# Cross-attention on eight cores: first queries laid out by copies, weight splits reordered, other fill around key scores, last sums on two engines

## The diff under test

The DMAs for the queries of the first batch row are replaced by twelve copies, six on ScalarE and six on VectorE, and GpSimd waits for those. The later key weights are split ahead of the queries; the low part of the second half of the value weights is made on GpSimd, not VectorE, under a semaphore of its own. VectorE takes the first maximum, and ScalarE copies its row, ahead of a key eviction. In blocks 2 to 14, and in part in the first, the fill around the key scores of units 0 and 1 is two steps before them, one between their pieces and none after them (it was one, one, one). In the last block GpSimd sums units 0 and 1 in four additions each, VectorE sums units 2 and 3, adds up the first output tile ahead of the third maximum, and inverts its deviation ahead of the last `normalise`. The core of the diff:

```diff
             sp.wait_ge(mask_loaded, 32)
             for j in range(NJ):
                 load_keys(0, j)
-            sp.wait_ge(q_lo_ready, NG)
-            load_queries(0)
...
             project_k(1, 1)
             turn_max(0)
-            project_k(1, 2, range(0, 1))
+            project_k(1, 2, range(0, 2))
             score_keys(0, 0)
             score_keys(0, 1)
-            project_k(1, 2, range(1, 2))
+            project_k(1, 2, range(2, 3))
             score_keys(0, 2)
             score_rows(1)
-            project_k(1, 2, range(2, 4))
-            project_v(1, 0, 4)
+            project_k(1, 2, range(3, 4))
+            project_v(1, 0, 5)
             turn_max(1)
-            project_v(1, 4, 6)
+            project_v(1, 5, 7)
...
                 score_rows(u)
                 project_k(t, 0)
                 turn_max(u)
-                project_k(t, 1, range(0, 1))
+                project_k(t, 1, range(0, 2))
                 score_keys(u, 0)
                 score_keys(u, 1)
-                project_k(t, 1, range(1, 2))
+                project_k(t, 1, range(2, 3))
                 score_keys(u, 2)
-                project_k(t, 1, range(2, 3))
 
...
             evict_k_hi(0, 2)
+            split_wk_hi(1)
             evict_v(0, 1)
             for g in range(NG):
                 act.wait_ge(q_raw_ready, g + 1)
                 nc.scalar.copy(q_nat[:, 0, g], q_raw[:, g].rearrange("p (b l) -> p b l", b=B)).then_inc(q_hi_ready, 1)
-            split_wk_hi(1)
+            act.wait_ge(q_hi_ready, NG)
+            for j in range(NJ):
+                nc.scalar.copy(q32[0:32, :, j], q_nat[32 * j:32 * j + 32, 0, :, 0].bitcast(F32)).then_inc(q32_set_act, 1)
+            for j in range(2):
+                nc.scalar.copy(q32[32:64, :, j], q_nat[32 * j:32 * j + 32, 0, :, 0].bitcast(F32)).then_inc(q32_set_act, 1)
+            evict_v(0, 2)
             split_wv_hi(1)
-            evict_v(0, 2)
 
 
             act.wait_ge(wk_lo_ready, 2)
-            act.wait_ge(wv_lo_ready, 2)
+            act.wait_ge(wv_lo_last_ready, 1)
             evict_k_hi(1, 0)
+            evict_max(0)
             evict_k_hi(1, 1)
-            evict_max(0)
             exps(0)
...
             evict_k_lo(0, 2)
+            split_wk_lo(1)
             for g in range(NG):
...
-            split_wk_lo(1)
-            split_wv_lo(1)
+            for j in range(2, NJ):
+                nc.vector.tensor_copy(q32[32:64, :, j], q_nat[32 * j:32 * j + 32, 0, :, 0].bitcast(F32)).then_inc(
+                    q32_set_dve, 1)
+            dve.wait_ge(q_lo_ready, NG)
+            for j in range(NJ):
+                nc.vector.tensor_copy(q32[64:96, :, j], q_nat[32 * j:32 * j + 32, 1, :, 0].bitcast(F32)).then_inc(
+                    q32_set_dve, 1)
+            row_max(0)
             evict_k_lo(1, 0)
             evict_k_lo(1, 1)
-            row_max(0)
             row_max(1)
             evict_k_lo(1, 2)
             chunk_sum(0)
...
-            u = LAST * NJ
-            row_max(u)
-            chunk_sum(u - 1)
-            row_max(u + 1)
-            chunk_sum(u)
-            row_max(u + 2)
-            normalise(LAST - 1)
-            chunk_sum(u + 1)
-            row_max(u + 3)
...
+            u = LAST * NJ
+            row_max(u)
+            chunk_sum(u - 1)
+            row_max(u + 1)
             tile_sum(0)
+            row_max(u + 2)
+            normalise(LAST - 1)
+            row_max(u + 3)
             chunk_sum(u + 2)
             for i in range(NSH):
                 part_sum(u + 3, i)
-            normalise(LAST)
             root_inverse(0)
             dve.wait_ge(rstd_ready, 1)
             nc.vector.scalar_tensor_tensor(
                 out=nmean[0:TR, :], in0=mv[0:TR, 0, 0:1], scalar=-1.0, in1=rstd[0:TR, 0:1],
                 op0=ALU.mult, op1=ALU.mult).then_inc(nmean_ready, 1)
+            normalise(LAST)
             tile_sum(1)
...
             query_blocks(0)
+            pool.wait_ge(wv_hi_ready, 2)
+            nc.gpsimd.tensor_tensor(wv_lo[:, 1], wv_raw[:, 1], wv_hi[:, 1].bitcast(F32),
+                                    ALU.subtract).then_inc(wv_lo_last_ready, 1)
...
+            tree = v_sb[0:SC, 0:6, 0:PW]
+            for j in range(2):
+                u = LAST * NJ + j
+                part = p_ring[0:SC, u % NPR]
+                pool.wait_ge(exp_done, (u + 1) * NSH)
+                if j == 0:
+                    pool.wait_ge(pv_done, LAST - 1)
+                else:
+                    pool.wait_ge(tail_sum_ready, j)
+                nc.gpsimd.tensor_tensor(tree, part[:, 0:6], part[:, 6:12], ALU.add).then_inc(tree_step, 1)
+                pool.wait_ge(tree_step, 3 * j + 1)
+                nc.gpsimd.tensor_tensor(tree[:, 0:3], tree[:, 0:3], tree[:, 3:6], ALU.add).then_inc(tree_step, 1)
+                pool.wait_ge(tree_step, 3 * j + 2)
+                nc.gpsimd.tensor_tensor(tree[:, 0], tree[:, 0], tree[:, 1], ALU.add).then_inc(tree_step, 1)
+                pool.wait_ge(tree_step, 3 * j + 3)
+                nc.gpsimd.tensor_tensor(p_sum[0:SC, LAST % 2, j], tree[:, 0], tree[:, 2],
+                                        ALU.add).then_inc(tail_sum_ready, 1)
```

More of the change, by code:

```diff
@@ L142, in build_program @@
         q32_loaded = sem("q32_loaded")
+        q32_set_act = sem("q32_set_act")
+        q32_set_dve = sem("q32_set_dve")
         wo_loaded = sem("wo_loaded")
@@ L154, in build_program @@
         wv_lo_ready = sem("wv_lo_ready")
+        wv_lo_last_ready = sem("wv_lo_last_ready")
         c_hi_ready = sem("c_hi_ready")
@@ L177, in build_program @@
         sum_ready = sem("sum_ready")
+        tree_step = sem("tree_step")
+        tail_sum_ready = sem("tail_sum_ready")
         pv_done = sem("pv_done")
@@ L236, in load_queries @@
             def load_queries(b):
-                if b:
-                    sp.wait_ge(qt_ready, b * NG)
+                sp.wait_ge(qt_ready, b * NG)
                 for j in range(NJ):
@@ L305, in _ @@
                     sp.dma_start(bo_out[:, :], bo.partition_broadcast(P)).then_inc(wo_loaded, 16)
-                    sp.wait_ge(q32_loaded, B * 12 * 16)
+                    sp.wait_ge(q32_loaded, (B - 1) * 12 * 16)
                     sp.dma_start(y[0:TR], x_rows.rearrange("(i p) n -> p i n", p=TR)).then_inc(x_in, 16)
@@ L354, in project_v @@
                     if step % 8 == 0:
-                        if t in (0, 2) and n == 0:
-                            pe.wait_ge(wv_lo_ready, t // 2 + 1)
+                        if t == 0 and n == 0:
+                            pe.wait_ge(wv_lo_ready, 1)
+                        if t == 2 and n == 0:
+                            pe.wait_ge(wv_lo_last_ready, 1)
                         if bank_taken(t, "v", n):
@@ L438, in denominators @@
                     for i in range(NSH):
-                        pe.wait_ge(sum_ready, t * NJ + 4 + i)
+                        pe.wait_ge(sum_ready, t * NJ + 2 + i)
                         mm = nc.tensor.matmul(
@@ L443, in denominators @@
                             start=(i == 0), stop=(i == NSH - 1), skip_group_check=True)
-                pe.wait_ge(sum_ready, t * NJ + 3 if t == LAST else (t + 1) * NJ)
+                if t == LAST:
+                    pe.wait_ge(sum_ready, t * NJ + 1)
+                    pe.wait_ge(tail_sum_ready, 2)
+                else:
+                    pe.wait_ge(sum_ready, (t + 1) * NJ)
                 for j in range(NJ - 1 if t == LAST else NJ):
@@ L478, in _ @@
             turn_max(0)
-            project_k(1, 2, range(0, 1))
+            project_k(1, 2, range(0, 2))
             score_keys(0, 0)
             score_keys(0, 1)
-            project_k(1, 2, range(1, 2))
+            project_k(1, 2, range(2, 3))
             score_keys(0, 2)
             score_rows(1)
-            project_k(1, 2, range(2, 4))
-            project_v(1, 0, 4)
+            project_k(1, 2, range(3, 4))
+            project_v(1, 0, 5)
             turn_max(1)
-            project_v(1, 4, 6)
+            project_v(1, 5, 7)
             score_keys(1, 0)
             score_keys(1, 1)
-            project_v(1, 6, 7)
+            project_v(1, 7, 8)
             score_keys(1, 2)
             score_rows(2)
-            project_v(1, 7, 13)
+            project_v(1, 8, 14)
             turn_max(2)
-            project_v(1, 13, 15)
+            project_v(1, 14, 16)
             score_keys(2, 0)
             score_keys(2, 1)
-            project_v(1, 15, 16)
+            project_v(1, 16, 17)
             score_keys(2, 2)
             score_rows(3)
-            project_v(1, 16, 21)
+            project_v(1, 17, 22)
             turn_max(3)
-            project_v(1, 21, 23)
+            project_v(1, 22, 23)
             score_keys(3, 0)
@@ L526, in _ @@
                 turn_max(u + 1)
-                project_k(t, 2, range(0, 1))
+                project_k(t, 2, range(0, 2))
                 score_keys(u + 1, 0)
                 score_keys(u + 1, 1)
-                project_k(t, 2, range(1, 2))
```

(12 more changed lines are left out.)

## What the kernel has to compute

```python
# x (32, 56, 512), ctx (32, 1500, 512), mask (32, 1500); H = 512, 32 heads of 16
Q = (x @ Wq.T + bq).reshape(B, 56, 32, 16)
K = (ctx @ Wk.T + bk).reshape(B, 1500, 32, 16)
V = (ctx @ Wv.T + bv).reshape(B, 1500, 32, 16)
scores = einsum('blhd,bvhd->bhlv', Q, K) / sqrt(16)
scores = where(mask != 0, scores, -inf)
attn = softmax(scores, axis=-1)
a = einsum('bhlv,bvhd->blhd', attn, V).reshape(B, 56, 512) @ Wo.T + bo
y = x + a
out = (y - mean(y)) / sqrt(var(y) + 1e-5) * ln_g + ln_b
```

## Where the time went without the edit

| | before |
|---|---|
| time, median of 3 runs | 522.13 us (521.26 to 524.61) |
| profiled execution | 522.18 us, span 520.4 us on core 2 (others 515.1 to 519.2) |
| busy share: TensorE, VectorE, ScalarE, GpSimd | 92%, 71%, 39%, 13% |
| chain that ended last, by engine | PE 78%, DVE 8%, DMA 7%, issue 3%, SPq 2%, ACT 1% |
| VectorE has the queries' last low part at | 38.28 us |
| ScalarE and VectorE split the later key weights | from 37.39 (1.47 us) and 38.90 (1.76 us) |
| last exponential of the kernel ends at | 507.2 us |

### One profiled run, no edit

The page is one execution under the profiler, slowest core; times in us unless marked ns, Lnnn a source line. Parts: engine busy times, 40 slices in busy tenths (PEclk is TensorE's granted clock), DMA queues, the critical chain, the costliest instruction groups (busy, mean ns, idle before and its releaser), DMA issues.

```text
span 520.4 us, 10528 instructions; the slowest of 8 cores (515.1 to 520.4 us)
## 1 busy us (share of the span) xinstructions
PE 479.3 (92%) x4468; PEld 424.2 (82%) x4468; DVE 368.7 (71%) x402; ACT 201.5 (39%) x390; POOL 68.7 (13%) x45
## 2 busy tenths in 40 slices
PE   0893799999989999999999999999999999999992
PEld 0792588898969889898979898998889798988771
DVE  2522268778766787878787677878787778779686
ACT  4431124335633333335643334345533343343332
POOL 4301000003330000003330000004410000020001
PEclk9998679999979999999999999999999999999997
DMA  7975244074711817074714734174807662525301
GB/s 210 234 201 106 96 82 98 2 172 114 176 41 39 224 46 170 3 170 114 175 46 99 201 71 107 37 158 107 203 3 155 183 134 46 120 59 121 80 1 35
DMA packets 22206, 57.79 MB, mean 111 GB/s; under 512 B 11080, under 2 KB 11208, under 8 KB 21904
## 3 DMA queue, kind: packets, MB, share of 16 engines
q1 hardware_dynamic: 22160, 57.12, 46.5%
HBM read 18.28 MB, written 0.46 MB: 36 GB/s over the span
## 4 chain that ended last, share of the span: by engine, by line
PE 78%; DVE 8%; DMA 7%; issue 3%; SPq 2%; ACT 1%; POOL 0%; ACTq 0%; DVEq 0%; POOLq 0%
PE ps_keys L403 14%; PE ps_rows L383 8%; PE ps_o L420 7%; PE ps_v L363 6%; PE ps_k L341 5%; PE ps_v L364 5%; PE ps_v L365 5%; PE ps_k L342 4%; PE ps_k L343 4%; DMA kk_sb<-k_hi_sb 4%; PE ps_v L341 3%; PE ps_k L363 3%; DMA raw_sb<-ctxT 3%; PE ps_k L364 3%; PE ps_k L365 3%
## 5 line engine op out<-in xcount | busy, mean ns | idle before, releaser
L820 DVE TENSOR_REDUCE m_raw_sb<-ps_rows 112x1 f32<-112x1500 f32 x64 | 110.1, 1721 | 95.3 <-PE ps_rows L383 95.3
L832 DVE TENSOR_REDUCE p_sum_sb<-p_ring_sb 125x112 f32<-125x1344 f32 x63 | 160.2, 2543 | 0.0
L678 ACT ACTIVATE p_ring_sb<-ps_keys 125x448 f32<-125x448 f32 x192 | 97.7, 544 | 68.0 <-PE ps_keys L403 68.0
L403 PEld LDWEIGHTS ps_keys<-qt_sb,kk_sb 99*125 99x125 f32 x768 | 100.3, 191 | 13.3 <-ACT p_ring_sb L678 6.9
L403 PE MATMUL ps_keys<-qt_sb,kk_sb 99*125 99x112 f32 x768 | 102.5, 270 | 3.5 <-ACT p_ring_sb L678 3.5
L363 PE MATMUL ps_v<-wv_hi_sb,c_hi_sb 128*125 128x256 f32 x248 | 73.4, 296 | 0.0
L364 PE MATMUL ps_v<-wv_lo_sb,c_hi_sb 128*125 128x256 f32 x248 | 69.9, 282 | 0.0
L365 PE MATMUL ps_v<-wv_hi_sb,c_lo_sb 128*125 128x256 f32 x248 | 69.9, 282 | 0.0
L341 PE MATMUL ps_k<-c_hi_sb,wk_hi_sb 128*128 128x500 f32 x124 | 53.0, 427 | 13.8 <-DVE c_lo_sb L805 12.3
L383 PE MATMUL ps_rows<-kk_sb,qt_sb 97*112 97x500 f32 x192 | 56.3, 403 | 7.5 <-issue 7.5
L984 POOL TENSOR_TENSOR qt_sb<-q_sb,const_sb 96x448 fp32r<-96x448 f32 x16 | 14.9, 932 | 323.2 <-PE ps_keys L403 293.9
(11 more groups left out here) (80 smaller groups left out, 625.9 us busy)
## 6 DMA issues: line engine op xcount, KB each, us to landing
kk_sb<-k_hi_sb SPq DMA_DIRECT2D x128, 187.5 KB, 3.3
raw_sb<-ctxT SPq DMA_DIRECT2D x24, 500.0 KB, 4.9
kk_sb<-k_lo_sb SPq DMA_DIRECT2D x64, 187.5 KB, 3.3
q_sb<-q_nat_sb SPq DMA_DIRECT2D x48, 28.0 KB, 1.9
p_ring_sb<-wvT SPq DMA_DIRECT2D x2, 512.0 KB, 11.6
p_ring_sb<-wqT SPq DMA_DIRECT2D x1, 1024.0 KB, 10.3
wo_out_sb<-woT SPq DMA_DIRECT2D x1, 1024.0 KB, 6.2
p_ring_sb<-wkT SPq DMA_DIRECT2D x1, 768.0 KB, 13.5
```

The costliest lines, as they stand in the source:

```text
L403: mm = nc.tensor.matmul(ps_keys[n % 2][0:SC, c * PW:(c + 1) * PW], kk[0:KR + 3, j, at:at + SC], q, start=True, stop=True)
L678: nc.scalar.activation(p_ring[0:SC, u % NPR, i * SH:(i + 1) * SH], ps_keys[n % 2][0:SC, 0:SH * PW].rearrange("p (c n) -> p c n", c=SH), AC ...
L820: nc.vector.tensor_reduce(m, ps_rows[0:PW, :, 0:SQ], AX.XY, ALU.max).then_inc(raw_max_ready, 1)
L832: nc.vector.tensor_reduce(p_sum[0:SC, t % 2, j], p_ring[0:SC, u % NPR].rearrange("p c n -> p n c"), AX.X, ALU.add).then_inc(sum_ready, 1)
```

## Timing with the edit

Run time went down by 4.5%.

The changed kernel takes 499.46 us (median; 498.07 to 500.85), against 522.77 us for the kernel before in the same comparison: ratio 0.9553, 95% interval 0.9508 to 0.9597, 23.3 us less. The forecast was 500.5 us. The profiled execution took 498.74 us; its slowest core is core 0 with a span of 497.0 us, the others have 493.9 to 496.2.

What follows compares the result with a forecast made beforehand. TensorE, busy 92% of the span, was taken as the bound. 522.1 - 19.5 (start) - 2.3 (end) - 0.8 (fill) = 499.5, with 1 us held back: 500.5 us, range 495 to 508 us.

Steps and rivals of the forecast that it cites:

- Copies instead of DMAs: At the start: query copies end near 40.5 us, query blocks near 41.5; score rows start at 42.4 us, not 51.4.
- The low part of the value weights on GpSimd just in time: At the start: low value weights, made on GpSimd ahead of the next key eviction, end near 44 us, just in time.
- Start worth 19.5 us: Between 40 and 71 us: 9.0 us of two waits, 3.5 us for the maximum and 7.0 us of clock.
- The clock's share: From 51 to 71 us: clock holds without long idle, so the other 16.5 us shrink by 0.41, 7.0 us.
- their 9 us: Before the first score rows: waits for query blocks (7.5 us) and low key weights (1.5 us) vanish, 9.0 us.
- the maximum 3.5 us: At the start: one maximum goes ahead of the key evictions it queued behind, saving TensorE 3.5 us.
- The fill worth 0.8 us at most: Fill around the key scores: the longer fill saves at most 0.8 us.
- The forecast's strongest rival: Thirteen blocks: longer fill delays exponentials and sums on VectorE, 13 us plus as much through clock, 526 us; slower chance 0.02.
- The end worth 2.3 us: Last block: tile statistics moved earlier (1.6 us) and the last operation no longer beside GpSimd (0.75 us), together 2.3 us.
- moving a tile's statistics ahead: Last block: the tile's statistics go to an earlier gap on VectorE, saving 1.6 us.
- an end of GpSimd's overlap: At the end: the last 1.45 us operation should no longer run beside GpSimd, saving 0.75 us.
- 1 us held back: Whole kernel: 1 us added to the forecast time for clock dips that move rather than vanish.

## Review

### Why the prediction was right, and which of its steps were wrong

The main cause of the gain is that TensorE no longer stands idle around the first unit's scores, and that its clock stays up with it. Before, it waited 1.5 us for key weights, 7.5 us for the first query blocks and 3.5 us for the first maximum, and from 51 to 71 us it had 0.59 of its clock; after, all three waits are gone and the window has 1.00. With the start's part of the change alone the kernel took 504.8 us against 522.1, 18.0 us by the ratio, of the 23.3 us in all. The other fill in the middle brought about 4 us, and the changed end cost 0.6.

- **Copies instead of DMAs: right.** It was said that the copies would end near 40.5 us, the query blocks near 41.5, and that score rows would start at 42.4 instead of 51.4. They were 40.56, 41.66 and 42.47.
- **The low part of the value weights on GpSimd just in time: right.** It ended at 42.16 + 2.40 = 44.56 us (44 forecast). ScalarE stood idle for 2.56 us until then and started its next eviction at once, and TensorE didn't wait for either.
- **Start worth 19.5 us: close.** From the kernel's start to the first row maximum of the second block the trace has 17.5 us less in the changed kernel, and 18.6 less with the start's part alone (medians of the eight cores). The clock's share was forecast as 7.0 us; with matmuls without use in both waits the clock stayed at 1.00 and the kernel took 514.4 us, 6.8 us less by the ratio. The Trainium skill, "TensorE: Matmul & The Clock Gate", section "What's actually happening", says that the clock is gated by how busy TensorE was shortly before, between two states of 1.2 and 2.4 GHz; these traces agree on the two levels and on the idle time as the trigger: 0.50 after the waits, 1.00 over the same stretch where TensorE had real work or the matmuls without use instead. They also show that work doesn't bring the clock back at once: in the kernel before TensorE worked on at 0.50 for 3.6 to 5.8 us after the first wait, and after the second for 8.7 to 9.6 us on seven cores and 6.8 on the eighth.
- **One piece of it was summed too simply.** The copies get their 9 us and the maximum 3.5 us in the forecast, the clock 7.0 us as a third item, from one mean of 0.59 over 20 us (0.41 of the 16.5 us is 6.8, not 7.0). The runs show that most of the clock belongs to the maximum: with its place alone changed the kernel took 514.5 us against 521.8 (7.2 us less for a wait of 3.5 us), and the mean clock of the window rose from 0.59 to 0.91 on the slowest cores (0.65 to 0.92 in the median) with the long wait still there. With the DMAs put back into the changed kernel it was 9.2 us slower, hardly more than the wait of 8.4 us itself. In the kernel before the clock falls in the first wait, and the work after it at half the clock loses 1.8 to 2.9 us (half its length). Around the second wait it falls again on all eight cores, and the work after it loses 4.3 to 4.8 us, on one core 3.4. Without the second wait there was no second fall on any core. But the wait doesn't always bring it: with the fill alone changed, one core of eight had the same wait of 3.5 us without a second fall. The 9.2 and the 7.2 us leave some 1.6 of the 18.0 us, about the wait for the key weights; no run isolates that.
- **The fill worth 0.8 us at most: wrong, it was about 4.** The forecast gave no working for this bound, though core 2 alone had 3.5 us of waits for exponentials. With the fill alone the stretch between the first row maxima of the second and of the last block fell from 394.4 to 390.5 us (medians of the cores), and the kernel took 516.3 us, 5.5 us less by the ratio. The waits for exponentials were 4.5 us (median of the cores) before and 1.6 with the fill alone, so 3 of the 4 us are these waits; the last 1 us isn't explained by a run. They stand where ScalarE's key eviction waits 1.2 to 2.4 us for DMAs that still read the old keys, with the exponentials behind it. The forecast's strongest rival, that the longer fill would delay exponentials and sums by 13 us and as much again through the clock, came out the other way: these waits shrank.
- **The end worth 2.3 us: wrong, it cost 0.6.** It was said that moving a tile's statistics ahead would bring 1.6 us and an end of GpSimd's overlap 0.75. On the first, the last normalisation starts only 0.9 us earlier (27.1 us after the first maximum of the last block, 28.0 before): what it waits for is now TensorE's products of the last unit, 2.49 us of work behind the last key scores, not VectorE's sums. On the second, the last operation with the mean went from 1.45 to 0.75 us, but the overlap wasn't ended, only moved: because the inverse deviation now comes ahead of the last normalisation, GpSimd's two operations of 1.26 us run beside its last two steps, which take 0.69 and 1.33 us instead of 0.31 and 0.28. TensorE's wait for them grows from 1.9 to 3.4 us. The last two output products take 1.8 to 2.05 us at the low clock on six cores and 1.11 on two; but before they were already slow on four cores (1.46 to 1.99 us, 1.11 on the others), and from the second of the two steps to the kernel's end both kernels take 8.1 us in the median. So it is the steps, 1.4 us longer, that outweigh the 0.9 us, and not the clock. With the inverse alone put back behind (one execution), the steps took 0.31 and 0.28 us again and the end was 1.6 us shorter; with the whole end of the kernel before, the changed kernel took 498.5 us, the same as with the new one. The Trainium skill, "GPSIMD Engine Reference", section "8. Key points", says that GpSimd shares its SBUF interfaces with VectorE and contends with VectorE instructions in a two-port mode or with two SBUF inputs; the trace agrees: the step with two SBUF tensors went from 0.28 to 1.33 us, while the product of PSUM and SBUF two steps ahead of it, wholly beside a GpSimd operation too, kept its 0.27. Both slowed steps end within 0.1 us of the end of the GpSimd operation beside them (487.54 and 487.49, 488.91 and 488.83 us). The step that went from 0.31 to 0.69 reads one SBUF tensor; whether it runs in such a mode no run shows.
- **The number: near by luck in part.** The forecast of 500.5 us was near the measured 499.5 because errors cancelled: the start was 2 us too large, the end 2.9 us too large, the fill 3.1 us too small, with 1 us held back. In the medians of the cores the three parts gained 20.8 us (17.5, 3.9 and -0.6), not 23.3. The rest is the spread of the cores, which the forecast didn't treat: the slowest stood 4.4 us above their median before (520.4 against 516.0) and 1.7 us after (497.0 against 495.3).

### What to carry to other kernels

An idle time of TensorE is to be priced with what its clock does afterwards, and a short second wait soon after a long one may cost more than its length: here 3.5 us of wait were worth 7.2 us. A mean clock over a long window doesn't tell which wait it belongs to; cut the window at the waits. A bound on waits is to be taken over all cores (3.3 to 5.4 us here, where one core had 3.5), and by asking which operation stands ahead of the one that is waited for. When work is pulled ahead of the last chain, look at what it starts on the engine that shares VectorE's memory path: here two small operations, a few microseconds earlier, took back all that two saved sums had brought.

### What the runs showed of the hardware that was not expected

Forty-four matmuls of 500 columns that nobody reads made the kernel 6.8 us faster. After the wait of 8.44 us, with the DMAs back in the changed kernel, the granted clock was 0.50 for 50 to 52 us, 0.60 for 52 to 54 and 1.00 from 54 on, 3.6 us after work began; on the eight cores this took 3.2 to 6.4 us. After the second wait of the kernel before, of only 3.5 us, TensorE worked at 0.50 for 8.7 to 9.6 us on seven cores and 6.8 on the eighth. And a small VectorE operation with two SBUF tensors that started beside a GpSimd operation of 1.26 us ended only 0.08 us after it, at 1.33 us instead of 0.28. The clock before the last two products isn't the same on all cores: from the first maximum of the last block to the end the changed kernel had 37.7 to 37.8 us on two cores and 38.4 to 38.7 on the other six, after the same wait of 3.4 us.
